# The last five octets of edges summed as one-hot products in place of gathers, and three key tiles per octet

**Trace summary.** How to read it: one execution, slowest core, us unless ns; L and a number is a source line. 1 busy time by engine, 2 the same in 40 slices (tenths; PEclk the granted TensorE clock), 3 DMA queues, 4 the chain that set the end, 5 groups by cost and what they waited for, 6 DMA issues and landing times.

```text
span 629.7 us, 10658 instructions
## 1 busy us (share of the span) xinstructions
PE 535.7 (85%) x3193; PEld 435.8 (69%) x3193; DVE 375.0 (60%) x1392; ACT 200.2 (32%) x402; POOL 430.2 (68%) x449
## 2 busy tenths in 40 slices
PE   0667998989899877899999999999999983389990
PEld 0556997877677765687887878787877851278880
DVE  6879777443343344555666666666666666626882
ACT  5673402100033001114343343424243331155430
POOL 7747777777777777777777777777777720474662
PEclk9979999999999988899999999999999986589996
DMA  8973333333333354335454545444444428473221
GB/s 278 273 224 109 107 105 102 104 101 101 109 101 106 105 158 136 107 102 154 131 150 135 151 130 155 144 143 149 136 151 134 147 86 243 120 214 112 84 86 40
DMA packets 41410, 85.38 MB, mean 136 GB/s; under 512 B 10809, under 2 KB 23034, under 8 KB 41155
## 3 DMA queue, kind: packets, MB, share of 16 engines
q0 software_dynamic: 21968, 61.03, 33.4%
q1 hardware_dynamic: 18372, 22.95, 11.6%
q10 hardware_dynamic: 1008, 0.65, 0.3%
HBM read 71.79 MB, written 12.81 MB: 134 GB/s over the span
## 4 chain that ended last, share of the span: by engine, by line
PE 60%; POOL 11%; DMA 9%; DVE 9%; issue 6%; ACT 1%; DVEq 0%; POOLq 0%; ACTq 0%
PE ps L929 23%; PE ps L991 13%; PE ps L980 6%; DMA gath<-xn_d,src_i 6%; POOL gath L591 5%; POOL acc_raw L591 4%; PE ps L1198 3%; PE ps L1207 3%; PE ps L946 3%; POOL both L637 2%; PE ps L957 2%; DVE raw_stats L1315 1%; DMA rel_of<-in_relation_of 1%; DMA both<-rows_d,inv_i 1%; PE ps L1014 1%
## 5 line engine op out<-in xcount | busy, mean ns | idle before, releaser
L591 POOL DMA_INDIRECT gath<-xn_d,src_i x264 | 254.5, 964 | 80.4 <-issue 68.2
L929 PE MATMUL ps<-wmat,gath 128*128 128x80 f32 (+1 forms) x1056 | 154.7, 287 | 15.8 <-DMA gath<-xn_d,src_i 14.6
L929 PEld LDWEIGHTS ps<-wmat,gath 128*128 128x128 f32 x1056 | 139.6, 194 | 33.6 <-DMA gath<-xn_d,src_i 18.4
L1385 DVE TENSOR_TENSOR wmat<-hit,wts 128x576 f32<-128x576 f32 (+1 forms) x100 | 63.1, 631 | 135.5 <-PE ps L929 135.4
L591 POOL DMA_INDIRECT acc_raw<-xn_d,src_i x104 | 100.9, 970 | 39.1 <-issue 25.9
L1410 DVE TENSOR_TENSOR acc_raw<-acc_raw,ps 128x144 f32 (+1 forms) x392 | 88.6, 267 | 43.0 <-PE ps L929 41.8
L929 PE MATMUL ps<-wmat,acc_raw 128*128 128x144 f32 x512 | 76.0, 292 | 11.9 <-ACT acc_raw L699 5.7
L929 PEld LDWEIGHTS ps<-wmat,acc_raw 128*128 128x128 f32 x512 | 68.2, 190 | 20.7 <-issue 11.4
L991 PE MATMUL ps<-wk_et,acc_raw 128*128 128x256 f32 (+1 forms) x200 | 53.5, 392 | 0.1
L991 PE MATMUL ps<-wq_wv,acc_raw 128*128 128x256 f32 (+1 forms) x200 | 52.1, 384 | 0.0
L637 POOL DMA_INDIRECT both<-rows_d,inv_i x25 | 24.2, 967 | 40.2 <-DVE inv_i L1685 32.8
(11 more groups left out here) (232 smaller groups left out, 719.4 us busy)
## 6 DMA issues: line engine op xcount, KB each, us to landing
rows_d<-both SPq DMA_DIRECT2D x24, 256.0 KB, 2.6
gath<-xn_d,src_i POOLq DMA_INDIRECT x264, 2.8
both<-in_x SPq DMA_DIRECT2D x24, 128.0 KB
both<-in_x SPq DMA_DIRECT2D x4, 640.0 KB, 9.8
xn_d<-both SPq DMA_DIRECT2D x4, 640.0 KB
acc_raw<-in_w_t SPq DMA_DIRECT2D x1, 2080.0 KB
acc_raw<-in_w_t SPq DMA_DIRECT2D x1, 2048.0 KB, 7.2
acc_raw<-xn_d,src_i POOLq DMA_INDIRECT x104, 2.8
```

Source lines behind the costliest of these rows:

```text
L591: g.indirect_dma_start(place_of(n), None, table, bass.IndirectOffsetOnAxis(ap=src_i[:, n:n + 1], axis=0)).then_inc(done, 16)
L929: ins = t_.matmul(ps_edge[quarter][:, m * w:(m + 1) * w], place_of(n)[:, m * P:(m + 1) * P], wmat_tiles[:, k, 0:w], start=k == pair[0], st ...
L1385: d.tensor_tensor(made, hit[:, :, 0:width(q)].unsqueeze(2).to_broadcast([P, w, B, width(q)]), wts[:, :, cut].rearrange("p b t -> p t b").u ...
```

**Timings so far.**

- median of 3 runs: 631.11 us (630.8 to 631.31)
- span of the profiled execution: 629.7 us
- TensorE (PE) matmuls busy: 535.7 us, 85%
- GpSimd (POOL) busy: 430.2 us, 68%
- VectorE (DVE) busy: 375.0 us, 60%
- ScalarE (ACT) busy: 200.2 us, 32%
- indirect gathers of edge rows: 392, eight to an octet
- share of the chain of waits: PE, POOL, DMA, DVE: 60%, 11%, 9%, 9%
- first product of the chain stage starts at: 263.7 us

**Task.**

```python
xn = _layernorm(x)
W = jnp.einsum('rb,bio->rio', comp, basis)          # 8 relations from 4 bases
h_all = jnp.einsum('ni,rio->nro', node_feats, W)    # node_feats is xn
msgs = h_all[src, edge_types]
agg = jax.ops.segment_sum(msgs, dst, num_segments=node_feats.shape[0])
h = gelu(agg + node_feats @ loop_w + h_bias + node_feats)     # then a layernorm
# beside it, on the same xn:
sm = softmax(key, axis=1); lam = einsum(sm, value); ...; query @ bn(lam)
# then x + both, and x + a top-1 mixture of 32 experts
```

**Modification.** Of the 49 octets of edges only the first 44 are gathered. The edges of the last five octets have the lowest destinations, few distinct ones (all within 30 nodes). For each pair of 128-edge columns VectorE builds a one-hot matrix of the source's place within its tile of 128 nodes and a matrix of weights over (base, source tile, destination in a window of 4, 3 or 2). Two matmuls multiply them into a fourth PSUM bank, and VectorE adds the result to a matrix S over source nodes. This runs in 20 steps, two to an octet, beside octets 4 to 13. In octet 14 TensorE multiplies S with the normalised x, which lies in SBUF (50 matmuls of 120 columns), and VectorE adds the result into acc at octet 23. The gathered octets use three PSUM banks in turn until octet 23. The key maximum takes three pairs of tiles to an octet instead of two, the exponentials three tiles instead of two, so that the stage beside which they stand has 19 octets instead of 24, and the chain begins at octet 19. Windows shrink in steps (36, 32, 24, 20). Staging of gathers reaches to octet 19.

```diff
-WIN, SLIM = 36, 20
-NARROW = 26
 PAIR = 2
 OCT = 8
 NOCT = -(-E // (P * OCT))
+NDO = 5
+GOCT = NOCT - NDO
+WIDTHS = ((0, 36), (3, 32), (16, 24), (20, 20), (GOCT, 4), (GOCT + 1, 3), (GOCT + 3, 2))
+WIN = 36
...
-MAXO = PAIRS // 2
-CHAIN0 = MAXO + PAIRS + 6
-STARTS = list(range(24, 48))
+TRIPLE = 3
+MAXO = PAIRS // TRIPLE
+SUMO = (NT - 1) // TRIPLE
+CHAIN0 = MAXO + SUMO + 7
+STARTS = list(range(19, 43))
...
-HIGH = 16
-STAGE = KD * B * 4
-EARLY = 16
+HIGH, UPPER = 14, 19
+STAGE = 32
+EARLY = 20
 RAW = 3
 FIRST_CLEAR = 6
-NEAR, MIDDLE = HIGH - 2, EARLY + 2
+NEAR, MIDDLE, FAR = HIGH - 2, 16, EARLY + 3
+DENSE0 = 4
+NDENSE = NDO * OCT // PAIR
+HALF_T = 13
+DN = 30
+FIRST_S = N - DN
+NS = DN + 3
+S_AT = HIGH * P
+S_LEN = HALF_T * NS
+WM_LEN = 2 * HALF_T * 4
+WM_AT = S_AT + S_LEN
...
-            for i in range(PAIRS):
+            for i in range(SUMO):
                 octet(i + q, "sum", i)
-            q += PAIRS
-            octet(q, "sum_last", PAIRS)
-            octet(q + 1, "small_a", None)
-            octet(q + 2, "small_b", None)
-            octet(q + 3, "small_c", None)
-            assert q + 4 == CHAIN0
-            for i in range(CHAIN0, NOCT):
+            q += SUMO
+            octet(q, "cross", SUMO)
+            octet(q + 1, "sum_last", None)
+            octet(q + 2, "small_a", None)
+            octet(q + 3, "small_b", None)
+            octet(q + 4, "small_c", None)
+            assert q + 5 == CHAIN0
+            for i in range(CHAIN0, GOCT):
...
-            c, i = divmod(n % STAGE, 4)
-            at = c * NPAD + HIGH * P + i * D
+            place = n % STAGE
+            if place >= 3 * KD * B:
+                return gath[:, place - 3 * KD * B, :]
+            c, i = divmod(place, 3)
+            at = c * NPAD + UPPER * P + i * D
             return acc_raw[:, at:at + D]
+
+        def dense_weights(j, w):
+
+            at = WM_AT + j * WM_LEN
+            return acc[:, :, at:at + 2 * HALF_T * w].rearrange("p (k b) n -> p k b n", b=B)
+
+        def dense_of(t):
+
+            half, at = divmod(t, HALF_T)
+            return acc[:, half:KD * B:2, S_AT + at * NS:S_AT + at * NS + DN]
...
-                    pool.wait_ge(multiplied, n + 1 if n >= (EARLY + 1) * OCT else n - STAGE + 1 + OCT)
+                    pool.wait_ge(multiplied, n + 1)
...
-                pe.wait_ge(added, KD * (4 * q + quarter + 1))
+                pe.wait_ge(added, KD * (last_in_bank(4 * q + quarter) + 5))
+                if q == FAR and quarter == 0:
+                    pe.wait_ge(dense_added, NDENSE + 1)
+                bank = ps_edge[bank_of(4 * q + quarter)]
                 for m in range(KD):
                     for k in pair:
                         n = OCT * q + k
@@ -926,7 +972,7 @@
                         elif m == 0:
                             pe.wait_ge(gathered[k], 16 * (q - EARLY) + 16)
                         w = B * width(q)
-                        ins = t_.matmul(ps_edge[quarter][:, m * w:(m + 1) * w], place_of(n)[:, m * P:(m + 1) * P],
+                        ins = t_.matmul(bank[:, m * w:(m + 1) * w], place_of(n)[:, m * P:(m + 1) * P],
...
+            def dense_product(k):
+
+                w = width(GOCT + k // 4)
+                n = B * 2 * HALF_T * w
+                pe.wait_ge(dense_built, k + 1)
+                pe.wait_ge(dense_added, k) if k > 0 else None
+                for j in range(PAIR):
+                    ins = t_.matmul(ps[3][:, 0:n].rearrange("p (b x) -> p b x", b=B), src_hot[:, k % 2, j, :], dense_weights(k % 2, w)[:, j, :, :],
+                                    start=j == 0, stop=j == PAIR - 1)
+                ins.then_inc(dense_mult, 1)
+
+            def cross(m):
+
+                pe.wait_ge(dense_added, NDENSE)
+                for t in range(NT):
+                    ins = t_.matmul(ps[3][:, m * B * DN:(m + 1) * B * DN].rearrange("p (b n) -> p b n", b=B), xn[:, t, m * P:(m + 1) * P], dense_of(t),
+                                    start=t == 0, stop=t == NT - 1)
+                if m == KD - 1:
+                    ins.then_inc(dense_mult, 1)
...
-                j = quarter // 2
+                if quarter % 2 == 1 and 0 <= 2 * (q - DENSE0) + quarter // 2 < NDENSE:
+                    dense_product(2 * (q - DENSE0) + quarter // 2)
                 if beside == "chain":
                     chain(q, quarter)
-                elif beside == "max":
-                    pe.wait_ge(max_done, 4 * i + quarter + 1)
-                    key_max(2 * i + j, quarter % 2, 2 * P * (2 * i + j), 2 * P)
+                elif beside == "max" and quarter > 0:
+                    d = TRIPLE * i + quarter - 1
+                    for m in range(KD):
+                        pe.wait_ge(max_done, 2 * d + m + 1)
+                        key_max(d, m, 2 * P * d, 2 * P)
...
-                elif beside == "sum" and quarter < 2:
-                    keys(2 * i + quarter, 2 * i + quarter + 2)
-                elif beside == "sum" and quarter == 2 and i == 0:
-                    weigh(NT - 1, 1)
-                elif beside == "sum" and i > 0:
-                    weigh(2 * i - 4 + quarter, 2 * i - 2 + quarter)
-                elif beside == "sum_last" and quarter < 2:
-                    weigh(2 * i - 2 + quarter, 2 * i + quarter)
+                elif beside == "sum":
+                    t = TRIPLE * i + quarter
+                    if i == 0 and quarter == 1:
+                        weigh(NT - 1, 1)
+                    elif i > 0 and quarter > 0:
+                        weigh(t - TRIPLE - 1, t - TRIPLE + 1)
+                    if quarter < TRIPLE:
+                        keys(t, t + 2)
+                elif beside == "cross":
+                    if quarter in (1, 2):
+                        cross(quarter - 1)
+                    else:
+                        for t in ((NT - 4, NT - 3), None, None, (NT - 2,))[quarter]:
+                            weigh(t, t + 2)
...
+                elif t is not None and quarter == 3:
+
+                    pe.wait_ge(added, KD * (OCT // PAIR * q + 2 + 4))
+                    product(t, 0, KD * B, once)
...
+            def dense_codes():
+
+                cut = slice(GOCT * OCT, NOCT * OCT)
+                v.wait_ge(src_loaded, 18)
+                v_own.mark(d.tensor_copy(src_f[:, :], src_i[:, cut]))
+                at = v_own.mark(d.tensor_scalar(src_high[:, :], src_i[:, cut], 1.0 / P, 0.5 / P - 0.5, ALU.mult, ALU.add))
+                own(at)
+                own(v_own.mark(d.tensor_scalar(src_high[:, :], src_high[:, :], ROUND, None, ALU.add)))
+                own(v_own.mark(d.tensor_scalar(src_high[:, :], src_high[:, :], -ROUND, None, ALU.add)))
+                v_own.mark(d.scalar_tensor_tensor(src_low[:, :], src_high[:, :], float(-P), src_f[:, :], ALU.mult, ALU.add))
+                for o in range(NDO):
+                    part = slice(o * OCT, o * OCT + OCT)
+                    v_own.mark(d.scalar_tensor_tensor(src_code[:, part], src_high[:, part], float(width(GOCT + o)),
+                                                      rel[:, (GOCT + o) * OCT:(GOCT + o + 1) * OCT], ALU.mult, ALU.add))
+                own(v_own.at)
...
+            def dense_build(k):
+
+                w, j = width(GOCT + k // 4), k % 2
+                n = 2 * HALF_T * w
+                cut = slice(PAIR * k, PAIR * k + PAIR)
+                if k >= 2:
+                    v.wait_ge(dense_mult, k - 1)
+                v_own.mark(d.tensor_tensor(src_hot[:, j, :, :], src_low[:, cut].unsqueeze(2).to_broadcast([P, PAIR, P]),
+                                           iota[:, :].unsqueeze(1).to_broadcast([P, PAIR, P]), ALU.is_equal))
+                at = v_own.mark(d.tensor_tensor(node_hit[:, :, 0:n], src_code[:, cut].unsqueeze(2).to_broadcast([P, PAIR, n]),
+                                                iota[:, 0:n].unsqueeze(1).to_broadcast([P, PAIR, n]), ALU.is_equal))
+                own(at)
+                coefficients = wts[:, :, GOCT * OCT + PAIR * k:GOCT * OCT + PAIR * k + PAIR]
+                d.tensor_tensor(dense_weights(j, w), node_hit[:, :, 0:n].unsqueeze(2).to_broadcast([P, PAIR, B, n]),
+                                coefficients.rearrange("p b t -> p t b").unsqueeze(3).to_broadcast([P, PAIR, B, n]), ALU.mult).then_inc(dense_built, 1)
+
+            def dense_add(k, base):
+
+                w = width(GOCT + k // 4)
+                v.wait_ge(dense_mult, k + 1)
+                v.wait_ge(dense_zeroed, -(-S_LEN // P))
+                v.wait_ge(dense_added, k) if k > 0 else None
+                place = dense_s[:, :, :, ds(base, w)]
+                d.tensor_tensor(place, place, ps[3][:, 0:B * 2 * HALF_T * w].rearrange("p (c t w) -> p c t w", t=HALF_T, w=w),
+                                ALU.add).then_inc(dense_added, 1)
+
+            def add_cross():
+
+                v.wait_ge(dense_mult, NDENSE + 1)
+                place = acc[:, :, FIRST_S:FIRST_S + DN]
```

(125 more changed lines are left out.)

40 lines of the change are left out of this document (16 added, 24 removed).

**Outcome.** The kernel now needs 3.1% less time.

The changed kernel takes 612.0 us (median of 4 runs, 610.17 to 617.97) against 631.21 us of the kernel before on the same chip (630.8 to 634.23). The ratio is 0.9693, with a 95% interval of 0.966 to 0.9726: faster by 19 us. An execution that took over 1.5% longer than the fastest of its kernel is left out of the ratios; that concerns one of the four with VectorE's one-hot work left out (609.81 us, whose trace is used only ahead of the chain and for the chain itself) and one of the ten with the gathers put back (643.71 us).

What follows compares the result with a forecast made beforehand. GpSimd's gathers bound the part ahead of the chain, TensorE the chain. 37 us to be had plus 3 us less TensorE work, minus 9 us of VectorE waits, start the chain about 31 us earlier: 600 us, range 588 to 613.

Steps and rivals of the forecast that it cites:

- the price of the new products on TensorE: Ahead of the chain: one-hot products add 11 us, 50 cross products 6, against 20 saved on edges: 3 us less work.
- GpSimd sets the pace ahead of the chain: Ahead of the chain: gathers at 1.24 us each set the pace; 40 fewer alone would start the chain near 213 us.
- After the change TensorE is the bound there: Ahead of the chain: TensorE will not follow GpSimd to 213 us; a sum octet with three tiles is bound by TensorE.
- A sum octet takes 11.1 us with three tiles: Octets ahead of the chain: with three tiles and two one-hot steps TensorE needs 11.1 us, against 8.0 us today.
- 9 us of new waits on VectorE: TensorE ahead of the chain: three PSUM banks instead of four and one one-hot bank used in turn take 9 us off.
- the strongest case for slower: One-hot steps: each of 20 holds TensorE about 3 us for VectorE, 60 us in all, ending near 651 us; slower 0.05.
- The 20 steps cost VectorE some 31 us: VectorE's one-hot steps: 1.3 to 2 us each, some 31 us; busy 22.1 of 39 us, it has room.
- 37 us of idle and stretched time to be had: TensorE ahead of the chain: 23 us in 12 sum octets plus some 3 us in each of five octets around them.
- The chain loses nothing and the tail stays: Chain and what follows: the chain keeps its 24 tiles and loses nothing, the tail stays; all gain lies ahead.

**Why the prediction was right, and where its sum was off.**

The forecast was 600 us (588 to 613), faster; measured were 612.0, at the upper end of the range. The direction and the mechanism hold; one term of the sum, the price of the new products on TensorE, was taken at half its size. That alone would have put the forecast at 614 us, outside the range; that 612.0 lies inside it by 1 us is luck, as other terms were off the other way.

The main cause of the gain: ahead of the chain stage GpSimd's gathers set the pace, and 40 of 392 are gone. Two runs show it from both sides. The kernel before with 40 of its gathers left out and nothing else changed took 603.18 us, against 632.67 for the kernel before on the same chip; the kernel after with 40 gathers put back into a place that nobody reads took 638.69 us there. In most rows of these traces a gather occupies GpSimd for 0.95 us plus 0.30 us of issue, 1.25 us each. On what such a span on GpSimd covers, the Trainium skill (Perfetto Trace Analysis, DMA Instruction — SWDGE (GPSIMD)) says that the profiler's end of it is when the last descriptor has been generated and not when the data has moved. The trace agrees: a gather's span ends after about 0.95 us, and the data lands 2.8 us after issue.

Point by point:

- *GpSimd sets the pace ahead of the chain, and would allow a start near 213 us.* Right. With the new products left out of TensorE, so that gathers bind again, the chain began at 216.7 us.
- *After the change TensorE is the bound there.* Right: it is busy for 51.00 of the 51 us from 132 to 183 and its waits for gathers (17.6 us before) are none. GpSimd, still without a pause in that stretch, waits for it later, for 18.1 us at once from 225 us on.
- *The new products cost TensorE 11 us in the one-hot steps and 6 us in the cross product, so that its work shrinks by 3 us.* This step failed. Start to start the steps cost 4 x 1.41 + 8 x 1.05 + 8 x 0.71 = 19.7 us and the cross product 2 x 5.6 = 11.2 us, 31 us instead of 17: against the 20 us that five octets of edges were forecast to save, TensorE's work ahead of the chain grows by 11 us. The error was one of reading. In this profile a float32 matmul is two instructions: a quarter of edges is four matmuls in the code and x8 in the profile, 25 products of the cross sum are x50, a tile's two key products are x4. The forecast divided a time by the number of instructions and multiplied it by the number of matmuls in the diff. A step of two 416-column products takes 1.41 us, 0.705 us a product or 1.69 ns a column, four periods of 2.4 GHz. The Trainium skill (FP8 and Floating Point Precision, TensorE Precision Notes) says that a true float32 product makes four passes through the array; the trace agrees, as an estimate by it, one period a column and pass, is 416 x 4 / 2.4 GHz = 0.693 us.
- That nearly the whole price of the products lies on the path was measured: with all but one step of them left out (29.5 us), and VectorE's part kept, the chain began 26.1 us earlier and the kernel took 587.49 us, some 26 us less than the change, whose ratio to the kernel before puts it at 613 us on that chip.
- *A sum octet takes 11.1 us with three tiles.* With the steps at their true price it is 12.1: from 125.90 to 137.99 us in the trace. Before, GpSimd's pace of 9.9 us carried two tiles.
- *9 us of new waits on VectorE, from the one-hot bank that is built, multiplied and added in turn and from three PSUM banks instead of four.* Too large for the cause named: with VectorE's one-hot work left out the chain began only 4.0 us earlier. TensorE is idle for 10.0 us ahead of the chain, but the larger waits there are others, 2.8 us for the key maximum and 3.3 us ahead of the small products. That the size nearly fits is luck. A round of 3 us in each step (the strongest case for slower) did not happen: one wait for an add into the matrix S over source nodes shows, 2.3 us long.
- *The 20 steps cost VectorE some 31 us, and it has room.* The cost was 39 us; the room was there, as those 4.0 us show.
- *37 us of idle and stretched time to be had.* Roughly right: of the 27.5 us of plain idle time 17.5 went, and the edge matmuls' busy time fell by 37.7 us where five octets account for 20, some 35 us together.
- *The chain loses nothing and the tail stays.* Not so in its parts: from its first product to the last one that opens a tile the chain takes 248.0 us instead of 244.0, for a wait that the change put into it (last section), and what follows takes 4.5 us less, which is not explained.

With the products at 31 us instead of 17 the same sum gives 31 - 14 = 17 us of gain and 614 us; measured were 19.

**What to carry to other kernels.**

When an engine that only feeds the others sets the pace, taking work from it pays until the next engine is full, and work that is moved to that next engine is paid in full: here 40 gathers were worth some 29 us by themselves, while the products that replaced them cost some 26 us, against some 20 us (an estimate from 1 us a quarter) of edge matmuls saved. Before pricing a new product from rows of others, count one known call of the code against its rows in the trace; a price per row is not a price per matmul. And look afterwards at who waits for whom: that GpSimd's longest wait for TensorE went from 0.3 to 18.1 us, and TensorE's waits for gathers from 17.6 us to none, says at once that the pace has passed to TensorE.

**What the runs showed that was not expected.**

In the small products just ahead of the chain, the kernel after runs at the lower of TensorE's two clock levels. TensorE waits 3.3 us for VectorE at 228.3 us, and from 231.6 to 242.8 its granted clock is 0.50, 1.2 GHz; the mean clock of the same stretch before is 0.80, after a wait of 1.0 us. Windows of these stretches, the kernel after first, then the kernel before:

```profile
231.60:242.80 11.20, 11.20 (x46) 10.07 (x46) 4.62 (x23) 1.87 (x2) 0.00 (x0) 0.50 0.00 0
```
```profile
255.00:263.70 8.70, 8.09 (x45) 6.91 (x45) 5.69 (x24) 1.87 (x2) 6.62 (x7) 0.80 0.37 102
```

The same sequence, from the first of these small products to the chain's first product, took 11.2 us (231.56 to 242.79) in the kernel after, 8.7 us (254.97 to 263.70) in the kernel before, and 7.0 us (230.43 to 237.46) in the kernel before with 40 gathers fewer, where a wait of 2.05 us stood ahead of it and the clock stayed at 1.00. So some 2.5 us of the gain are given back there, 4 against the full clock; the forecast had no term for it. A reading that was not tested by itself: before, waits for gathers spread the last quarters of edges over VectorE's work on these products; after, the gathered rows lie ready, the quarters run off in one go (five of them from 223.67 to 228.3 us), and TensorE stands idle until VectorE is done. In its favour: in the two runs in which TensorE waits for gathers again, the new products left out or the gathers put back, the wait for VectorE there is 0.3 us and none.

A second loss lies in the chain. The sum of the cross product is added into acc only at octet 23, and TensorE's edges of that octet wait for the add, which stands in VectorE's order behind a tile's normalisation and routing. The timeline of TensorE there, and the window behind the wait, in the kernel after:

```profile
284.49 1.62 PE L975 MATMUL ps<-wmat,gath 128*128 128x80 f32 x8 [2.67 <-DVE acc_raw L1542]
285.90 3.11 PE L1025 MATMUL ps<-cmat,both 128*128 128x512 f32 x4
```
```profile
284.40:290.00 5.60, 5.51 (x20) 3.38 (x20) 0.85 (x4) 1.99 (x3) 3.09 (x4) 0.70 0.55 179
```

L1542 is the add. The wait is 2.7 us, and behind it the granted clock is 0.70: the product that opens the next tile took 3.11 us, where the one before it took 1.92. From the first to the last of these opening products the chain takes 248.0 us in the kernel after, and also with the new products or VectorE's one-hot work left out (248.0 and 248.1), but 244.0 us in the kernel before and 244.3 in that with 40 gathers fewer. The cross product had ended at 211.3 us, so the add could stand earlier in VectorE's order; that was not tried.
